# Second attention of a transformer block: its output pass in rounds of one key tile, with work of both neighbours in its first and last rounds

## The diff under test

A step becomes a round of one key tile: both halves' `shifted`, two scores, both halves' `values2` of the tile before, two more scores. There are 16 rounds; the lag is one tile. The first two `shifted` stand ahead of and between the last `down` products. The sums move from banks 5 and 6 to 6 and 7, the second moments bank from 7 to 5, and the waits for the sums go to the first `values2` and to the second turn. A new semaphore `sum_ready` releases each half of the sums by itself. `values(0)` writes bank 0 instead of 2 and is spread one quarter a round over the last four rounds; the query and key projections come two a round in rounds 9 to 12.

```diff
--- before.py
+++ after.py
@@ -52,7 +52,6 @@
 GS = GH * CT
 NS = NG * GS
 NP = 2 * CT * NG
-LAG = 3
 RING = 3
 
 
@@ -62,20 +61,31 @@
 WINDOW_SCORES = 4 * (NT + 1 - WINDOW_FROM)
 TURN_STEP = WINDOW_FROM + GS // 4
 
-
-TURN_AT = tuple((GS * (g + 1) - WINDOW_SCORES) // 2 for g in range(1, NG))
-OUT_AT = tuple(2 * CT * (g + 1) + LAG for g in range(NG - 1))
-QK1_AT = tuple((NS - WINDOW_SCORES) // 2 + o for o in range(8))
+RAMP = 2
+
+
+
+ROUNDS = CT * NG
+TURN_AT = tuple(1 + (GS * (g + 1) - WINDOW_SCORES) // 4 for g in range(1, NG))
+OUT_AT = tuple(CT * (g + 1) + 1 for g in range(NG - 1))
+QK1_FROM = 1 + (NS - WINDOW_SCORES) // 4
+VALUES_FROM = QK1_FROM + 4
 S1_BANKS = (0, 3)
-V1_BANKS = (2, 6)
+V1_BANKS = (0, 6)
 V2_BANKS = (0, 1, 6, 7)
-Z_BANKS = (2, 7)
-GU_BANK, SUM_BANK = 3, 5
+Z_BANKS = (2, 5)
+GU_BANK, SUM_BANK = 3, 6
+TURN_BANKS = (Z_BANKS[1], 7, 7, 7)
 
 
 def window_pair(n, i):
     first = 4 * (n - WINDOW_FROM) + 2 * i
     return range(first, first + 2) if n >= WINDOW_FROM else ()
+
+
+def round_pair(k, i):
+    first = WINDOW_SCORES + 4 * (k - 1) + 2 * i
+    return range(first, min(first + 2, NS))
 
 
 
@@ -98,7 +108,7 @@
 PER_FEED = {
     **{f"w_loaded_{k}": 16 * len(range(k, NT, RING)) for k in range(RING)},
     "z_ready": NT, "z_out": NT, "gu_ready": NT, "silu_out": NT, "inter_out": NT, "inter_high": NT, "inter_low": NT,
-    "down_step": NT, "sum_out": LT, "xr_loaded": 16, "out_stored": 16,
+    "down_step": NT - 1, "sum_ready": LT, "sum_out": LT, "xr_loaded": 16, "out_stored": 16,
 }
 
 
@@ -391,7 +401,7 @@
                     for k in range(RING):
                         sp.wait_ge(sorted_stored[k], 16 * len(range(k, NT, RING)))
                 else:
-                    sp.wait_ge(S["down_step"], fed(b, "down_step", NT))
+                    sp.wait_ge(S["sum_ready"], fed(b, "sum_ready", LT))
                 if not last:
                     fixed_rows1()
                 if not first:
@@ -602,17 +612,18 @@
                 for j in range(NP):
                     g, u = j // (2 * CT), j % (2 * CT)
                     wait("t2_ready", j + 1)
-                    if j >= 4:
-                        wait("pv2_step", j - 2 - j % 2)
+                    if j >= 4 and j % 2 == 0:
+                        wait("pv2_step", j - 2)
                     if j == 2 and not first:
-                        act.wait_ge(S["down_step"], fed(b, "down_step", NT))
+                        act.wait_ge(S["inter_low"], fed(b, "inter_low", NT))
                     nc.scalar.activation(probs[:, u // 2 % 2, u % 2 * 2:u % 2 * 2 + 2, :],
                                          psum[:, 2 + u % 2 * 2:4 + u % 2 * 2, :], ACT.Exp)\
                         .then_inc(S["p2_out"], 1)
-                    if u == LAG - 1 and g >= 1:
+                    if u == 1 and g >= 1:
                         o2_evac(g - 1)
-                    if j in QK1_AT and not last:
-                        queries_keys1(b + 1, QK1_AT.index(j))
+                    if j % 2 and 0 <= j // 2 - QK1_FROM < 4 and not last:
+                        for o in range(2):
+                            queries_keys1(b + 1, 2 * (j // 2 - QK1_FROM) + o)
                 o2_evac(NG - 1)
 
             for o in range(8):
@@ -684,8 +695,8 @@
 
             def totals(b):
                 dve.wait_ge(S["xr_loaded"], fed(b, "xr_loaded", 16))
-                dve.wait_ge(S["down_step"], fed(b, "down_step", NT))
                 for s in range(LT):
+                    dve.wait_ge(S["sum_ready"], fed(b, "sum_ready", s + 1))
                     nc.vector.tensor_tensor(x_res[:, s, :], psum[:, SUM_BANK + s, :], x_res[:, s, :], ALU.add)\
                         .then_inc(S["sum_out"], 1)
 
@@ -752,7 +763,7 @@
                     wait("max2_turned", g + 1)
                     if g >= 2:
                         wait("max2_rows", 64 * (g - 1))
-                    rows = psum[0:GH * CT, 7, 0:P]
+                    rows = psum[0:GH * CT, TURN_BANKS[g], 0:P]
                     nc.vector.tensor_scalar(max2_h[:, g % 2, :].bitcast(F32R), rows, -1.0, None, ALU.mult)\
                         .then_inc(S["max2_high"], 1)
                     wait("max2_high", g + 1)
@@ -791,19 +802,21 @@
                 if not first:
                     totals(b)
 
-                for j in range(NP + LAG):
-                    for s in range(WINDOW_SCORES + 2 * j, min(WINDOW_SCORES + 2 * j + 2, NS)):
+                for k in range(1, ROUNDS + 1):
+                    for s in round_pair(k, 0):
                         maximum(s)
-                    if j in TURN_AT:
-                        turn(TURN_AT.index(j) + 1)
-                    if j in OUT_AT:
-                        outputs(OUT_AT.index(j))
+                    if k in TURN_AT:
+                        turn(TURN_AT.index(k) + 1)
+                    if k in OUT_AT:
+                        outputs(OUT_AT.index(k))
+                    for s in round_pair(k, 1):
+                        maximum(s)
                     for half in range(2):
-                        if j == QK1_AT[4 * half + 3] + 1 and not last:
+                        if k == QK1_FROM + 2 * half + 2 and not last:
                             split1(b + 1, half)
-                outputs(NG - 1)
                 if not last:
                     values1(b + 1, 0)
+                outputs(NG - 1)
                 if not first:
                     dve.wait_ge(S["out_stored"], fed(b, "out_stored", 16))
 
@@ -836,11 +849,12 @@
                                             start=c == 0, stop=c == CT - 1)
                 last.then_inc(S["qk1_ready"], 1)
 
-            def values(t):
-                for c in range(CT):
+            def values(t, parts=range(CT)):
+                for c in parts:
                     last = nc.tensor.matmul(psum[:, V1_BANKS[t], :], h[:, c, t * P:(t + 1) * P],
                                             qkv_w[:, c, 2 * D:3 * D], start=c == 0, stop=c == CT - 1)
-                last.then_inc(S["v1_ready"], 1)
+                if c == CT - 1:
+                    last.then_inc(S["v1_ready"], 1)
 
             def moments(b, n, turned=True):
                 if n >= 2:
@@ -877,7 +891,9 @@
                     nc.tensor.matmul(psum[:, SUM_BANK + s, :], r(inter_h[lhs]), r(w_l), start=False, stop=False)
                     last = nc.tensor.matmul(psum[:, SUM_BANK + s, :], r(inter_l[lhs]), r(w_h), start=False,
                                             stop=n == NT - 1 and g == 1)
-                if s == LT - 1:
+                if n == NT - 1:
+                    last.then_inc(S["sum_ready"], 1)
+                elif s == LT - 1:
                     last.then_inc(S["down_step"], 1)
 
             def batch(b, first=False, last_batch=False):
@@ -891,6 +907,8 @@
                     i = n % 4 * 4 + n // 4
                     if n % 4 == 0:
                         wait(f"keys1_{n // 4}", 48)
+                    if n == 0:
+                        wait("v1_out", 1)
                     if n >= 4 and n % 2 == 0:
                         wait("s1_max", n // 2 - 1)
                     bank = psum[:, S1_BANKS[n // 2 % 2] + n % 2, :]
@@ -989,16 +1007,18 @@
                 def turn(g):
                     wait("s2_max", GH * CT * (g + 1))
                     if g == 0 and first:
-                        wait("v2_out", CT)
+                        wait("k2_out", LT)
                     elif g == 0:
                         pe.wait_ge(S["z_out"], fed(b, "z_out", TURN_STEP + 1))
                     elif g < NG - 1:
                         wait("max2_low", g)
-                        if g == 1 and not first:
-                            pe.wait_ge(S["z_out"], fed(b, "z_out", NT))
+                        if g == 1 and first:
+                            wait("v2_out", CT)
+                        elif g == 1:
+                            pe.wait_ge(S["sum_out"], fed(b, "sum_out", LT))
                     else:
                         wait("y_out", 1)
-                    nc.tensor.transpose(psum[0:GH * CT, 7, 0:P], max2[:, g].rearrange("p e h t -> p (e h t)"), ident[:])\
+                    nc.tensor.transpose(psum[0:GH * CT, TURN_BANKS[g], 0:P], max2[:, g].rearrange("p e h t -> p (e h t)"), ident[:])\
                         .then_inc(S["max2_turned"], 1)
 
                 def shifted(j):
@@ -1008,10 +1028,10 @@
                     if j < 2:
                         wait("q2_out", LT)
                         wait("k2_out", LT)
-                        if not first:
+                        if first:
+                            wait("max2_low", 1)
+                        else:
                             pe.wait_ge(S["inter_out"], fed(b, "inter_out", NT))
-                            if j:
-                                pe.wait_ge(S["sum_out"], fed(b, "sum_out", LT))
                     else:
                         wait("p2_out", j - 1)
                     kt = u // 2
@@ -1025,7 +1045,9 @@
```

(53 more changed lines are left out.)

## The computation

```python
x = x + attn1(causal_conv(x, taps=cond_2048) + b)     # 16 heads of 32, causal, ALiBi bias, softmax
x = x + ffn(attn2(x))                                 # per batch (8 batches of 256 x 512)

def attn2(x, mask, Wq, Wk, Wv, b):                    # x: (B, C=256, T=512), 16 heads of 16
    Q, K, V = (proj(W) for W in (Wq, Wk, Wv))
    att = einsum('bhqd,bhkd->bhqk', Q, K) * (1.0 / math.sqrt(Dh)) + b[0]
    att = softmax(att * m + (1.0 - m) * NEG_INF)
    return einsum('bhqk,bhkd->bhqd', att, V)          # transposed back to (B, C, T)

def ffn(h):                                           # 512 -> 2048 -> 512, spline-coded weights
    return einsum('bsi,hi->bsh', silu(h @ gate_w.T) * (h @ up_w.T), down_w)
```

## Baseline

| | us |
|---|---|
| median of 3 runs | 1505.21 (1502.68 to 1513.51) |
| profiled execution, own time | 1511.62 |
| its span | 1509.7 |
| TensorE (PE) busy | 1324.3 (88%) |
| VectorE (DVE) busy | 756.1 (50%) |
| ScalarE (ACT) busy | 524.6 (35%) |
| GpSimd (POOL) busy | 359.9 (24%) |
| mean granted TensorE clock | 0.904 of full speed |
| chain that ended last | PE 67%, DVE 9%, DMA queue of SyncE 6%, POOL 5%, ACT 4% |

### Its profile

How to read it: one execution, slowest core, us unless ns; L and a number is a source line. 1 busy time by engine, 2 the same in 40 slices (tenths; PEclk the granted TensorE clock), 3 DMA queues, 4 the chain that set the end, 5 groups by cost and what they waited for, 6 DMA issues and landing times.

```text
span 1509.7 us, 23370 instructions
## 1 busy us (share of the span) xinstructions
PE 1324.3 (88%) x8680; PEld 726.5 (48%) x8680; DVE 756.1 (50%) x1173; ACT 524.6 (35%) x698; POOL 359.9 (24%) x203
## 2 busy tenths in 40 slices
PE   4484499889989999899989999899998999899988
PEld 3252144555545645555545545555445555456335
DVE  5344551557434762457534762457515673356612
ACT  1121144223523245223533235223452235332452
POOL 3089610073001800055000910047000730000000
PEclk9796579998999969999989978999599989999589
DMA  9856804264134703165033812166042731256024
GB/s 319 251 178 194 258 7 98 85 144 153 28 74 140 220 20 79 54 172 175 22 79 128 220 33 57 44 182 192 6 99 85 180 115 43 58 149 190 16 99 153
DMA packets 80495, 181.10 MB, mean 120 GB/s; under 512 B 14405, under 2 KB 54293, under 8 KB 70709
## 3 DMA queue, kind: packets, MB, share of 16 engines
q1 hardware_dynamic: 78352, 175.21, 40.0%
q0 software_dynamic: 1280, 4.20, 1.0%
q10 hardware_dynamic: 768, 0.26, 0.1%
HBM read 106.41 MB, written 21.14 MB: 84 GB/s over the span
## 4 chain that ended last, share of the span: by engine, by line
PE 67%; DVE 9%; SPq 6%; POOL 5%; issue 5%; ACT 4%; DMA 4%; DVEq 0%; ACTq 0%; POOLq 0%
PE psum L1032 11%; PE psum L835 8%; PE psum L1020 7%; PE psum L986 7%; PE psum L876 5%; PE psum L877 4%; PE psum L878 4%; SPq L364 4%; PE psum L865 3%; PE psum L841 3%; PE psum L854 3%; PE psum L955 2%; PE psum L920 2%; PE psum L937 2%; DVE max L706 2%
## 5 line engine op out<-in xcount | busy, mean ns | idle before, releaser
L749 DVE TENSOR_REDUCE max<-psum 128x1 f32<-128x512 f32 x512 | 329.7, 685 | 138.1 <-PE psum L986 135.2
L609 ACT ACTIVATE probs<-psum 128x1024 f32<-128x1024 f32 x256 | 254.9, 1023 | 230.9 <-PE psum L1032 172.9
L986 PE MATMUL psum<-k,q 52*128 52x512 f32 x512 | 170.7, 547 | 58.8 <-DVE max L749 35.3
L1032 PE MATMUL psum<-probs,v 128*32 128x256 f32 x2048 | 197.8, 472 | 22.9 <-ACT o L592 18.1
L495 POOL TENSOR_TENSOR h<-h_in,tap 128x1024 f32<-128x1024 f32 x7 | 13.3, 1899 | 741.2 <-DVE low L663 741.2
L1020 PE MATMUL psum<-q,k 54*128 54x512 f32 x512 | 155.5, 587 | 11.1 <-DVE o L689 4.7
L986 PEld LDWEIGHTS psum<-k,q 52*128 52x128 f32 x512 | 84.4, 226 | 138.7 <-DVE max L749 78.3
L835 PE MATMUL psum<-h,qkv_w 128*128 128x256 f32 x512 | 128.1, 396 | 18.3 <-DVE h L642 18.1
L570 ACT ACTIVATE probs<-psum 128x1024 f32<-128x1024 f32 x64 | 62.3, 1022 | 195.8 <-PE psum L941 195.8
L505 POOL TENSOR_TENSOR h<-h,products 128x1024 f32<-128x1024 f32 x49 | 128.1, 2614 | 3.8
L1020 PEld LDWEIGHTS psum<-q,k 54*128 54x128 f32 x512 | 57.3, 216 | 130.7 <-issue 86.2
(11 more groups left out here) (106 smaller groups left out, 1766.4 us busy)
## 6 DMA issues: line engine op xcount, KB each, us to landing
stack<-wd_sorted SPq DMA_DIRECT2D x64, 1024.0 KB, 5.9
stack<-high SPq DMA_DIRECT2D x128, 128.0 KB, 2.4
stack<-low SPq DMA_DIRECT2D x64, 128.0 KB, 2.4
q<-high SPq DMA_DIRECT2D x128, 64.0 KB, 2.3
k<-high SPq DMA_DIRECT2D x128, 64.0 KB, 2.3
wd_sorted<-stack SPq DMA_DIRECT2D x8, 1024.0 KB, 4.7
h_in<-in_x_lanes SPq DMA_DIRECT2D x9, 512.0 KB, 3.9
x<-in_x_rows SPq DMA_DIRECT2D x8, 512.0 KB, 6.5
```

What stands on the lines that cost most here:

```text
L609: nc.scalar.activation(probs[:, u // 2 % 2, u % 2 * 2:u % 2 * 2 + 2, :], psum[:, 2 + u % 2 * 2:4 + u % 2 * 2, :], ACT.Exp)\
L749: nc.vector.reduce_max(max2[:, g, e, i, t:t + 1], psum[:, s % 2, :], AX_X).then_inc(S["s2_max"], 1)
L986: nc.tensor.matmul(psum[:, e, :], r(q2[rows, g, i, t * P:(t + 1) * P]), r(k2[rows, g, i, :]), start=True, stop=True).then_inc(S["s2_ready" ...
L1032: last = nc.tensor.matmul(psum[e * BLK:(e + 1) * BLK, 6, queries], v2[:, kt, head, :], probs[:, kt % 2, e, queries], start=kt + half == 0, ...
```

## Timing with the edit

Faster: a run takes 4.6% less time than it did.

The changed kernel takes 1434.95 us (median; 1431.22 to 1440.45) beside 1514.66 us for the kernel before on the same chips (1492.41 to 1527.66): the ratio is 0.9543, 95% interval 0.9506 to 0.9581. The difference of the medians is 79.7 us; applied to the 1505 us the prediction started from, the ratio gives 69 us, and 50 were forecast.

A forecast was written before the change was run, and what follows sets the result against it. It took TensorE's in-order issue in the second attention's output pass as the bound and counted idle time filled: 7.5 us per batch, 52 over seven, the last about 2; 50 off 1505 gave 1455 us, range 1434 to 1478.

The forecast's parts named there:

- The step on the clock: Half-clock phase (372 to 379.5 us) of the second attention's output pass costs 2.0 us; a denser start saves 0.5 us expected.
- The step on the start: Start of the output pass: first two key products and exponentials under the last down products, saving 2 us per batch.
- The step on changes of kind: Output pass rounds: back-to-back value products save about 0.2 us a round, 1.5 us in 16 rounds after maxima.
- The step on the tail: End of the output pass: next batch's values (3.60 us) fill idle time between rounds, saving 3.5 us per batch.
- The prediction's rival: Query and key stage at half clock adds 10 us per batch, about 1520 us; slower by over 1% had chance 0.03.
- The figure of 168 us for one batch: Whole kernel: one batch after the first was said to take about 168 us, the output pass stretch 73 of them.

## Review

### Why the prediction was right, and its terms were not

**The main cause.** In the output pass of the second attention, TensorE alternates key products, scores and value products. In rounds of one whole key tile it keeps nearly full clock there; in the single half-tile steps of the kernel before it did not. Two pairs of kernels show it, each with the values in one piece behind the last transposes. With the new start of the pass, which takes the first two key products under the last down products, steps took 1500.9 us and rounds 1406.6 us. With the old start, steps (the kernel before) took 1515.1 us and rounds 1424.6 us. That is 91 to 94 us (89 in the first pair without the longest run with steps). The first pair differs in the order of the pass alone; the second also in the PSUM banks of the sums and in the waits that go with them. With steps the first part of the pass, up to the next batch's first projection, ran at a granted clock of 0.58 to 0.94, that is part of the time at 1.2 instead of 2.4 GHz; with rounds at 0.95 to 1.00.

The whole change is this gain and two smaller terms: the new start brought another 14 to 18 us (20 without that longest run), and spreading the next batch's values over the last rounds lost 28.

**How much of it is the clock.** The price is read inside the kernel before: the same 186 products of that part took 29.3 us at 0.94 and 36.9 us at 0.58. An estimate for the whole pass: one batch had 10.5 us at half clock and took 67.8 us, another 34.3 us and took 75.6 (twice the missing share times the length, in both parts of the pass), which is 0.33 us per microsecond at half clock and 64.4 us without any. The six passes averaged 71.8 us, so about 7.4 us a batch was clock. Rounds with the old start take 61.0 us at full clock, so about 3.4 us a batch was order. The last batch's pass had 41 us at half clock by the same count, about 13 us by this price, so that over the seven passes some 58 of the 91 us are clock. The Trainium skill, page "TensorE: Matmul & The Clock Gate", section "What's actually happening", says that the gate goes by how busy TensorE has been. The two levels are in the traces here, but the profile's busy share does not tell the stretches apart: steps at a clock of 0.58 were busy 34.91 of 36.90 us, and rounds at 1.00 only 26.05 of 30.0.

**The step on the clock was mis-sized.** The prediction took 0.5 us a batch for it, from one pass with 7.5 us at 0.50. That pass was the mildest of the six: three of them had 0.58 over 37 us, and the last batch's pass had 0.68 over 64.5 us. The measured term is about 7.4 us a batch. For the last pass 2 us or less were forecast, and it went from 64.5 to 45.6 us. The prediction also gave the reason to the denser start, and that is not it: rounds behind the old start had 0.95 to 1.00, steps behind the new one still fell to 0.58.

**The step on the start was right in size.** Taking the first two key products and exponentials under the last down products was put at 2 us a batch. It measured 2.4 to 3.6 us in the pass, and 18 us in the time of the kernel with rounds, 14 us with steps.

**The step on changes of kind was mis-sized, since part of the gain was a stall.** It said 1.5 us a batch from fewer switches between kinds of products. The order as a whole brought about 3.4 us by the estimate above. In the batch that was read, the kernel before waits 2.3 us for the copy of the outputs ahead of value products, and rounds with the old start never do; what is left is about 1 us, an estimate. The prediction had booked the longer of these two stalls, 1.36 us, under the tail, as idle time for the values to fill. The maxima do hold the rounds back, as it said: each second pair of scores waits about 0.31 us for one, 2.1 us in all where steps waited 0.4. The waits of TensorE in one pass of the kernel before, and in one with rounds and the old start:

```profile
PE psum L1032 <- ACT o L592: 2.3, 2, 1.4
PE psum L986 <- DVE max L749: 0.4, 1, 0.4
...
PE psum L1002 <- DVE max L760: 2.1, 6, 0.5
```

How the order's gain divides between the two parts of the pass can't be read cleanly, since in rounds the first part holds four sets of value products (32 of them) more.

**The step on the tail had the wrong sign.** Spreading the next batch's values over the last rounds was to bring 3.5 us a batch. With the values put back behind the last transposes, and nothing else but the wait for their copy, the kernel took 1406.6 instead of 1435 us. The 3.6 us were not exposed work: under them TensorE's jump back to the top of its loop was hidden. Once they were gone, TensorE stood idle for 3.5 to 4.1 us at the five jumps, and the clock fell, so that the next stage, from the next batch's first scores to the output pass of its first attention, took 17.1 to 22.5 us instead of about 15 (27.6 us in sum). Writing out TensorE's loop, with every wait and the order of products kept, removed gap and low clock together and gave 1405.3 us. The Trainium skill, page "Runtime: NRT & Kernel Launch", section "Instruction fetch mechanics", says that a taken branch whose target is out of the prefetched window has to fetch it first, and the execution stalls. The traces agree: each of the five jumps has a 16 KB packet of instructions inside the gap and another about 4 us behind it, and with the loop written out the run has 69 such packets instead of 81. At the first of these jumps the packet takes 1.3 of the 4.1 us and lands 1.9 us before the first product, so what fills the rest of the gap stays open.

The prediction's rival was a half clock during the query and key stage, brought by the new mixture of products. A stage did lose its clock, but another one and for another reason: the projections stayed at 1.00, and the scores behind the jump fell after 4 us of idle TensorE.

So the forecast of 1455 us stood 20 us from the measured time by errors that partly cancel, and that is luck in good part: the clock brought far more than allowed for, and the tail lost where it was to gain. The measured 1434.95 us lies one microsecond above the lower end of the stated range (1434 to 1478). The figure of 168 us for one batch, on which nothing in the sum rests, was low too: the ends of the passes in the kernel before lie 164 to 176 us apart.

**What stays open.** What in the mixture of products holds the clock was not separated: the size of a round, its lag of one tile instead of three steps, and the pairing of the value products changed together. The busy share alone doesn't say it, as shown above. In the stretches read, rounds do have more products in a microsecond, 7.4 against 6.3 in steps, but no run varied that alone.

### What to carry to other kernels

Read the granted clock of TensorE over every repeat of a stage before costing a reordering, because one repeat can be the mildest; another order of the same products can be worth more through the clock than through the stalls it removes. Before moving work away from the end of a loop body, ask what its products hide: here 3.6 us of products covered a jump of about 4 us, and without them the jump showed in full. Price the parts of a compound change apart; here one of three cost 28 us of what the others won.

### What the runs showed of the hardware that I had not expected

- A jump back of TensorE's loop left TensorE idle for 3.5 to 4.1 us when only four short transposes were queued ahead of it, and for 0.26 to 0.70 us behind 3.6 us of products. Each of the five jumps has a 16 KB packet of instructions in the gap that takes 1.1 to 1.6 us.
- The idle 4 us took the clock down for the work behind it: the stretch from the last transposes to the next output pass, about 21 to 26 us long, had a mean clock of 0.60 to 0.84, and 1.00 where there was no gap.
- The kernel with steps varied from 1492 to 1528 us from run to run, the one with rounds from 1431 to 1440. In the runs of the kernel with steps beside the experiments the time went with the clock: 1502.7 us at 0.911, 1524.5 us at 0.891.
